# Query and key slots turned by a DMA transpose instead of TensorE transposes, in a fused decoder layer

**Profile.** One profiled execution on the slowest core, in us unless ns is written; L12 is line 12 of the kernel. 1 busy time (PEld: TensorE's weight loads), 2 busy tenths in 40 slices (PEclk: granted clock), 3 DMA queues, 4 the chain that ended last, 5 costly groups with the idle time before them and its releaser, 6 DMA issues.

```text
span 792.6 us, 35209 instructions
## 1 busy us (share of the span) xinstructions
PE 704.8 (89%) x14018; PEld 547.6 (69%) x14018; DVE 640.1 (81%) x1724; ACT 621.4 (78%) x1606; POOL 527.2 (67%) x1118
## 2 busy tenths in 40 slices
PE   0468899999999999999999999999999999999863
PEld 0246677777777777777777777777777777777642
DVE  4357888888888888888888888888888888888742
ACT  1447788888888888888888888888888888888631
POOL 5345567776677767777677767767677767766533
PEclk9999999999999999999999999999999999999975
DMA  5223222122222221222221222112121222222100
GB/s 167 59 66 79 35 38 39 34 38 43 38 35 38 41 41 37 35 39 43 38 35 37 42 41 38 34 38 43 37 39 35 41 42 37 35 38 43 26 18 11
DMA packets 167444, 33.52 MB, mean 42 GB/s; under 512 B 142064, under 2 KB 166768, under 8 KB 167280
## 3 DMA queue, kind: packets, MB, share of 16 engines
q1 hardware_dynamic: 166416, 29.73, 19.9%
q10 hardware_dynamic: 864, 1.53, 0.5%
HBM read 10.25 MB, written 4.19 MB: 18 GB/s over the span
## 4 chain that ended last, share of the span: by engine, by line
ACT 36%; PE 21%; issue 20%; DVE 12%; POOL 8%; ACTq 1%; DMA 1%; SPq 0%; DVEq 0%; POOLq 0%
PE psum L777 14%; ACT cross_stacked L538 7%; ACT cross_values L476 6%; PE psum L834 5%; ACT self_values L476 4%; ACT ffn_tanh L521 3%; POOL self_split L374 3%; ACT self_inputsT L447 3%; DVE cross_qk L694 3%; POOL self_split L372 3%; ACT self_slots L462 3%; PE psum L784 3%; DVE self_normed L667 2%; DVE ffn_normed L667 2%; ACT cross_slots L464 2%
## 5 line engine op out<-in xcount | busy, mean ns | idle before, releaser
L411 POOL TENSOR_TENSOR ffn_hidden<-ffn_hidden 128x384 f16<-128x384 f32 x64 | 58.9, 921 | 121.7 <-ACT ffn_hidden L529 121.7
L538 ACT ACTIVATE cross_stacked<-psum 128x1024 f16<-128x1024 f16 x64 | 65.5, 1024 | 56.0 <-PE psum L834 56.0
L701 DVE TENSOR_REDUCE self_neg_max<-psum 128x16 f32<-128x1024 f32 x64 | 78.4, 1225 | 34.2 <-PE psum L777 34.2
L701 DVE TENSOR_REDUCE cross_neg_max<-psum 128x16 f32<-128x1024 f32 x64 | 78.4, 1225 | 11.8 <-PE psum L777 11.2
L538 ACT ACTIVATE self_stacked<-psum 128x1024 f16<-128x1024 f16 x64 | 65.5, 1024 | 22.9 <-PE psum L834 22.9
L512 ACT ACTIVATE cross_probs<-psum 128x1024 f32<-128x1024 f32 x64 | 65.6, 1025 | 2.2 <-PE psum L777 1.9
L713 DVE RECIPROCAL self_inv_sum<-psum 128x128 f32<-128x128 f32 x64 | 60.5, 946 | 7.7 <-PE psum L777 7.7
L512 ACT ACTIVATE self_probs<-psum 128x1024 f32<-128x1024 f32 x64 | 65.9, 1030 | 0.5 <-PE psum L777 0.4
L348 POOL TENSOR_TENSOR rstd<-var_eps,minus_half 128x3 f32<-128x3 f32 x72 | 62.0, 861 | 5.7
L713 DVE RECIPROCAL cross_inv_sum<-psum 128x128 f32<-128x128 f32 x64 | 60.9, 951 | 0.4 <-PE psum L777 0.3
L730 DVE SCALAR_TENSOR_TENSOR ffn_gated<-ffn_tanh,psum 128x384 f32<-128x384 f32 x64 | 35.5, 554 | 28.8 <-ACT ffn_tanh L521 28.8
(11 more groups left out here) (141 smaller groups left out, 2219.9 us busy)
## 6 DMA issues: line engine op xcount, KB each, us to landing
self_key_diag<-self_stacked SPq DMA_DIRECT2D x256, 32.0 KB, 2.0
cross_key_diag<-cross_stacked SPq DMA_DIRECT2D x256, 32.0 KB, 2.0
context<-in_ctx SPq DMA_DIRECT2D x64, 64.0 KB, 2.2
out_x<-x_all SPq DMA_DIRECT2D x64, 64.0 KB, 1.8
x_all<-in_x SPq DMA_DIRECT2D x3, 896.0 KB, 6.3
x_all<-in_x SPq DMA_DIRECT2D x1, 832.0 KB, 11.8
w_int<-in_w_int ACTq DMA_DIRECT2D x1, 576.0 KB, 8.0
c_bfloat<-in_c_bfloat ACTq DMA_DIRECT2D x1, 448.0 KB, 5.5
```

What stands on the lines that cost most here:

```text
L411: pool.tensor_tensor(F.hidden16[:, 1], F.hidden[:], F.hidden16[:, 0], ALU.subtract).then_inc(F.hidden_low, 1)
L538: act.activation(s.stacked[:, p.u].rearrange("p a n -> p (a n)"), s.lin.bitcast(F16), ACT.Copy).then_inc(s.stacked_ready, 1)
L701: dve.tensor_reduce(s.neg_max[:], s.scores.rearrange("p b (h k) -> p (b h) k", k=SEQ), AX.X, ALU.max, negate=True).then_inc(s.max_ready, 1)
```

**Old kernel.**

| | before |
|---|---|
| time, median of 3 runs (lowest to highest) | 796.38 us (795.28 to 796.5) |
| the profiled execution: its time / its span | 794.42 us / 792.6 us |
| TensorE matmul busy | 704.8 us (89%) |
| VectorE busy | 640.1 us (81%) |
| ScalarE busy | 621.4 us (78%) |
| GpSimd busy | 527.2 us (67%) |
| mean granted clock of TensorE | 0.982 |
| DMA queue of the loads, spreads and stores | 29.73 MB, 19.9% of 16 engines' span |

**Reference program.**

```
q, k, v = heads(layernorm(x) @ Wqkv.T)
scores  = rotate(q) @ rotate(k).T / sqrt(8) + decay(|i - j|)     # causal
x = x + merge(softmax(scores) @ v) @ Wo.T
q, k, v = heads(layernorm(x) @ W_q.T + b_q), heads(ctx @ W_k.T + b_k), heads(ctx @ W_v.T + b_v)
x = x + merge(softmax(q @ k.T / sqrt(8)) @ v) @ W_o.T + b_o
h = layernorm(x)
x = x + (silu(h @ w_gate.T) * (h @ w_up.T)) @ w_down.T           # w_* are integers / 127
```

**Modification.** SyncE issues one DMA transpose per attention and pair, from `slots` straight to `stacked`, 128 x 1024 float16 elements, when GpSimd has written the low parts. The 8 transposes on TensorE and ScalarE's copy of 128 x 1024 go. The spread of the keys now waits for the transpose to land, on the same SyncE program. `slots` has two buffers, and ScalarE waits for the transpose of two pairs earlier before it writes one. Where TensorE waited for ScalarE's copy before it used `lin` again, it now waits for the last readers of the projections that stand there. SyncE's store moves ahead of the spread for B.

```diff
--- before.py
+++ after.py
@@ -169,7 +169,7 @@
             s.lin, s.scores = psum[:, bank, :], psum[:, score_bank:score_bank + 2, :]
 
             s.inputsT = sb(f"{n}_inputsT", [128, 2, 2, TOK], F16)
-            s.slots = sb(f"{n}_slots", [128, 2, HEADS, SLOT], F16)
+            s.slots = sb(f"{n}_slots", [128, 2, 2, HEADS, SLOT], F16)
             s.stacked = sb(f"{n}_stacked", [128, 2, 2, GROUPS * TOK], F16)
             s.key_diag = sb(f"{n}_key_diag", [128, 2, 2 * GROUPS, 4, SEQ], F16)
             s.values = sb(f"{n}_values", [128, 2, 8, 4, 2 * DH])
@@ -187,8 +187,7 @@
             s.high_ready = sem(f"{n}_high_ready")
             s.values_ready = sem(f"{n}_values_ready")
             s.low_ready = sem(f"{n}_low_ready")
-            s.slots_turned = sem(f"{n}_slots_turned")
-            s.stacked_ready = sem(f"{n}_stacked_ready")
+            s.slots_turned = [sem(f"{n}_slots_turned{u}") for u in range(2)]
             s.scores_ready = sem(f"{n}_scores_ready")
             s.max_ready = sem(f"{n}_max_ready")
             s.max_split = sem(f"{n}_max_split")
@@ -289,13 +288,22 @@
                 sp.dma_start(context[:, p.u, :], a["ctx"][p.first * TOK:(p.first + 1) * TOK, :]).then_inc(context_loaded[p.u], 16)
 
             @for_live_pairs
+            def turn_slots(s, p):
+
+                sp.wait_ge(s.low_ready, index(p, 1))
+                if p.first >= 2:
+                    sp.wait_ge(s.scoresT_ready, index(p, -1))
+                sp.dma_start_transpose(s.stacked[:, p.u].rearrange("p a (g t) -> p (a g) t", t=TOK),
+                                       s.slots[:, p.u].rearrange("p a h s -> p (a h s)")).then_inc(s.slots_turned[p.u], 16)
+
+            @for_live_pairs
             def spread_keys(s, p):
 
                 if p.first < 2:
                     sp.wait_ge(s.cleared, 1)
                 if p.first >= 2:
                     sp.wait_ge(s.scoresT_ready, index(p, -1))
-                sp.wait_ge(s.stacked_ready, index(p, 1))
+                sp.wait_ge(s.slots_turned[p.u], half_count(p, 16))
                 for h in range(4):
                     rows = slice(SLOT * h, SLOT * (h + 1))
                     sp.dma_start(s.key_diag[rows, p.u, :, h, :], s.stacked[rows, p.u, 1, :].rearrange("p (n k) -> p n k", k=SEQ)).then_inc(s.diag_ready[p.u], 16)
@@ -314,9 +322,11 @@
             def step(at):
 
                 load_context(at(2))
+                turn_slots(A, at(1))
                 spread_keys(A, at(1))
+                turn_slots(B, at(3))
+                store(at(8))
                 spread_keys(B, at(3))
-                store(at(8))
 
             run(step, {n + 1: (lambda n=n: load_rest(n)) for n in range(4)})
             sp.wait_ge(stored, 16 * PAIRS)
@@ -361,8 +371,8 @@
             @for_live_pairs
             def split_low(p):
                 pool.wait_ge(A.high_ready, index(p, 1))
-                pool.tensor_tensor(A.slots[:, 0, :, 16:24], rot[:, 0], A.slots[:, 0, :, 0:8], ALU.subtract)
-                pool.tensor_tensor(A.slots[:, 1, :, 8:16], rot[:, 1], A.slots[:, 1, :, 0:8], ALU.subtract).then_inc(A.low_ready, 1)
+                pool.tensor_tensor(A.slots[:, p.u, 0, :, 16:24], rot[:, 0], A.slots[:, p.u, 0, :, 0:8], ALU.subtract)
+                pool.tensor_tensor(A.slots[:, p.u, 1, :, 8:16], rot[:, 1], A.slots[:, p.u, 1, :, 0:8], ALU.subtract).then_inc(A.low_ready, 1)
 
             def split_input(n, source, turned, p):
 
@@ -402,8 +412,8 @@
             @for_live_pairs
             def cross_low(p):
                 pool.wait_ge(B.high_ready, index(p, 1))
-                pool.tensor_tensor(B.slots[:, 0, :, 16:24], cross_qk[:, 0], B.slots[:, 0, :, 0:8], ALU.subtract)
-                pool.tensor_tensor(B.slots[:, 1, :, 8:16], cross_qk[:, 1], B.slots[:, 1, :, 0:8], ALU.subtract).then_inc(B.low_ready, 1)
+                pool.tensor_tensor(B.slots[:, p.u, 0, :, 16:24], cross_qk[:, 0], B.slots[:, p.u, 0, :, 0:8], ALU.subtract)
+                pool.tensor_tensor(B.slots[:, p.u, 1, :, 8:16], cross_qk[:, 1], B.slots[:, p.u, 1, :, 0:8], ALU.subtract).then_inc(B.low_ready, 1)
 
             @for_live_pairs
             def hidden_low(p):
@@ -456,13 +466,14 @@
                 act.wait_ge(F.input_turned, index(p, 1))
                 act.activation(F.inputT[:].rearrange("p a t -> p (a t)"), F.gate[:, 0:TOK].bitcast(F16), ACT.Copy).then_inc(F.inputT_ready, 1)
 
-            def high_parts(s, q, k):
-
-
-                act.activation(s.slots[:, 0, :, 0:16].rearrange("p h (r d) -> p h r d", d=DH),
+            def high_parts(s, q, k, p):
+
+                if p.first >= 2:
+                    act.wait_ge(s.slots_turned[p.u], half_count(p, 16, -1))
+                act.activation(s.slots[:, p.u, 0, :, 0:16].rearrange("p h (r d) -> p h r d", d=DH),
                                q.unsqueeze(2).broadcast_to([128, HEADS, 2, DH]), ACT.Copy)
-                act.activation(s.slots[:, 1, :, 0:8], k, ACT.Copy)
-                act.activation(s.slots[:, 1, :, 16:24], k, ACT.Copy).then_inc(s.high_ready, 1)
+                act.activation(s.slots[:, p.u, 1, :, 0:8], k, ACT.Copy)
+                act.activation(s.slots[:, p.u, 1, :, 16:24], k, ACT.Copy).then_inc(s.high_ready, 1)
 
             @for_live_pairs
             def take_values(s, p):
@@ -485,7 +496,7 @@
             @for_live_pairs
             def self_high(p):
                 act.wait_ge(A.rotated, index(p, 1))
-                high_parts(A, rot[:, 0], rot[:, 1])
+                high_parts(A, rot[:, 0], rot[:, 1], p)
 
             @for_live_pairs
             def cross_values(p):
@@ -495,7 +506,7 @@
             @for_live_pairs
             def cross_high(p):
                 act.wait_ge(cross_qk_ready, index(p, 1))
-                high_parts(B, cross_qk[:, 0], cross_qk[:, 1])
+                high_parts(B, cross_qk[:, 0], cross_qk[:, 1], p)
 
             @for_live_pairs
             def take_shift(s, p):
@@ -527,15 +538,6 @@
                 if p.first >= 1:
                     act.wait_ge(F.down_ready, index(p))
                 act.activation(F.hidden16[:, 0], F.hidden[:], ACT.Copy).then_inc(F.hidden_high, 1)
-
-            @for_live_pairs
-            def take_stacked(s, p):
-                act.wait_ge(s.slots_turned, index(p, 1))
-
-                if p.first >= 2:
-                    act.wait_ge(s.scoresT_ready, index(p, -1))
-                    act.wait_ge(s.diag_ready[p.u], half_count(p, 64, -1))
-                act.activation(s.stacked[:, p.u].rearrange("p a n -> p (a n)"), s.lin.bitcast(F16), ACT.Copy).then_inc(s.stacked_ready, 1)
 
             def step(at):
 
@@ -545,7 +547,6 @@
                 self_values(at(1))
                 ffn_tanh(at(8))
                 take_shift(A, at(2))
-                take_stacked(A, at(1))
                 turn_cross_in(at(3))
                 exponent(A, at(2))
                 hidden_high(at(8))
@@ -553,7 +554,6 @@
                 cross_values(at(3))
                 turn_self_in(at(0))
                 take_shift(B, at(4))
-                take_stacked(B, at(3))
 
             run(step, {LAG_CROSS: lambda: act.wait_ge(cross_cleared, 1)})
 
@@ -590,13 +590,15 @@
             done(dve.tensor_scalar(decay[:], decay[:], MAX_DECAY, 1 / SCORE_SCALE, ALU.min, ALU.mult))
             done(dve.tensor_scalar(decay[:], decay[:], kpos, None, ALU.mult))
             dve.wait_ge(self_slots_cleared, 1)
-            dve.memset(A.slots[:, 0, :, 24:27], 1.0)
-            k1, k2, k3 = (A.slots[:, 1, :, n] for n in (24, 25, 26))
+            dve.memset(A.slots[:, 0, 0, :, 24:27], 1.0)
+            dve.memset(A.slots[:, 1, 0, :, 24:27], 1.0)
+            k1, k2, k3 = (A.slots[:, 0, 1, :, n] for n in (24, 25, 26))
             done(dve.tensor_copy(k1, decay[:]))
             done(dve.tensor_tensor(decay_rest[:, 0], decay[:], k1, ALU.subtract))
             done(dve.tensor_copy(k2, decay_rest[:, 0]))
             done(dve.tensor_tensor(decay_rest[:, 1], decay_rest[:, 0], k2, ALU.subtract))
-            dve.tensor_copy(k3, decay_rest[:, 1])
+            done(dve.tensor_copy(k3, decay_rest[:, 1]))
+            dve.tensor_copy(A.slots[:, 1, 1, :, 24:27], A.slots[:, 0, 1, :, 24:27])
             def split_weights(w16, w):
 
                 done(dve.tensor_scalar(w16[:, 0], w, W_SCALE, None, ALU.mult))
@@ -788,7 +790,8 @@
             def turn_self(p):
                 pe.wait_ge(split_done[0], index(p, 1))
                 if p.first >= 1:
-                    pe.wait_ge(A.stacked_ready, index(p))
+                    pe.wait_ge(A.rotated_a, index(p))
+                    pe.wait_ge(A.values_ready, index(p))
                 turn_parts(A.lin, 0, split[0]).then_inc(A.inputs_turned, 1)
 
             @for_live_pairs
@@ -796,7 +799,8 @@
                 pe.wait_ge(split_done[1], index(p, 1))
                 pe.wait_ge(split_done[3], index(p, 1))
                 if p.first >= 1:
-                    pe.wait_ge(B.stacked_ready, index(p))
+                    pe.wait_ge(cross_qk_ready, index(p))
```

(15 more changed lines are left out.)

**Effect.** The kernel now needs 17.8% more time.

The changed kernel takes 938.31 us (932.32 to 942.34, four runs) against 795.83 us (median of four runs): a ratio of 1.1782, 95% interval 1.1747 to 1.1816, or 142 us more. The profiled execution took 942.34 us, its span is 940.5 us.

The account below looks back on a forecast made before the run. SyncE's in-order loop was taken to bound the kernel: 2 x 4 + 5.5 = 13.5 us a step, 2.4 us more than 11.14, about 150 us over 64 steps, giving 945 us, range 800 to 1080 us.

Parts of the forecast that it names:

- SyncE's loop is 2 L + 5.5 us a step, L being the time from issue to landing, and it sets the pace once L is over 2.8 us: SyncE, in order each step: two transpose landings plus 5.5 us of spreads and context load, against a step of 11.14 us.
- L is about 4 us: Each DMA transpose on SyncE: issue to landing estimated at 4 us, between loads of 2.2 us (64 KB) and 6.1 us (256 KB).
- The transposes and the copy come off the chain, 1.5 us a step: Cross slots, mid-kernel: 8 TensorE transposes (0.46 us) and ScalarE's copy (1.02 us) leave the chain, 1.5 us of a step.
- the strongest rival: Transpose lands as fast as a 64 KB load; SyncE's loop is 9.9 us, kernel about 735 us; faster was given 0.14.
- The chain through the score matmuls has room for such an L: Score matmuls: their chain spans several steps and can absorb a landing of about 4 us, so SyncE sets the pace.

**Why the prediction was right.**

**The main cause** is that the transposes put two waits for a DMA's landing into SyncE's program, which works in order, and that this program became longer than a step. With nothing of the old work taken away, two added transposes of spare tiles that nobody waits for left the kernel at 797.2 us (796.1 without them); with SyncE waiting for each of them ahead of the spread it took 946.9 us. The changed kernel takes 938.3 us. So the wait alone makes up the loss. Before the change SyncE had time over in each step: it waited 313 us in all for ScalarE's copies. After it, it waits 219 us for landings, and its round is the step, 13.33 us against 11.14.

**SyncE's loop is 2 L + 5.5 us a step, L being the time from issue to landing, and it sets the pace once L is over 2.8 us**: right. L is 3.1 us in the median, over that bound, and in the chain of waits of the changed kernel 81% of the span is SyncE's issues and DMAs in flight. With the self slots left to TensorE and ScalarE one L leaves the loop, and the kernel took 784.5 us. With the context load moved under the landing of the self transpose it took 895.4 us, 0.67 us less for each step, as that issue is 0.60 us long.

**L is about 4 us**: the term that was mis-sized. It had been put between a 64 KB load (2.2 us) and a 256 KB load of the crowded start (6.1 us). The 128 x 1024 transpose takes 3.1 us in the median; in the mean of the 64 steps it takes 3.6 us for the self slots and 3.2 us for the cross slots, as some landings take up to 5.2 us. Two landings so make 6.8 us and not 8, 1.2 us less than was put. The rest of the loop takes 6.6 us and not 5.5, 1.1 us more: in the mean the two spreads take 5.6 us where a step of the trace before had 5.1, the context load's issue 0.73 us where it had 0.43 (the median is now 0.60), and the gaps between pieces, put at nothing, 0.3 us. These two errors nearly cancel, so that the sum came out at 13.5 us against 13.33 measured is luck. The mechanism was the right one. A round without any stretched issue or landing is 12.3 us, the 11.67 us seen where the context load is hidden and its 0.65. The last 1.0 us is issues and landings that now and then take longer, as the context load did with 1.77 us. The kernel before shows such issues too (a store of 1.35 us), but there SyncE had time over. In a loop of one engine each of them counts. What stretches them was not tried.

**The transposes and the copy come off the chain, 1.5 us a step**: right as a reading of the chain before, but worth little. While SyncE sets the pace it is worth next to nothing: with the TensorE transposes and ScalarE copies still in and SyncE waiting, 946.9 us, without them 938.3 us. Where SyncE does not set the pace, with only the cross slots turned by DMA, the kernel took 784.5 us: the cross half, with the second buffer and the store's new place that go with it, brought 11.5 us, 0.18 of the 1.48 us per step. The 0.46 and 1.02 us came off, but the way from written slots to turned slots is now 3.1 us through the DMA where it was 2.5 us through TensorE and ScalarE (one step of the trace before, 409.15 to 411.68 us), and in the chain between 200 and 600 us the share of TensorE's matmuls rose from 12% to 25%. That these two took the rest of the gain is read from the trace and was not tested. So the forecast of the strongest rival, about 735 us for a transpose that lands in time, looks too low; no run here has both attentions on the DMA with SyncE free, with the transposes issued from another engine's program for instance, so this stays open.

**The rival, a transpose that lands as fast as a plain 64 KB load,** did not come about: 3.1 against 2.2 us. The Trainium skill, "Advanced Engine Details and Errata", X-Bar Transpose (TRN2), has transposing DMAs as fast as regular ones. No run here moves the same 256 KB by a plain DMA in mid-kernel, so the trace does not contradict it as a rate; but the transpose's issue alone holds SyncE for 1.27 us against 0.60 us for a plain one.

**The chain through the score matmuls has room for such an L**: right as far as the changed kernel can show it. In the changed kernel SyncE waits 36 us in all for slots that are not yet written, 23 us of it in one wait, and 219 us for landings: the engines that write the slots run ahead of it. How much room is left was not measured.

**TensorE's clock** is a companion and not the cause: between 200 and 600 us the granted clock was 1.00, the 2.4 GHz level throughout, before, and 0.91 in the mean after, so at times the 1.2 GHz level, while TensorE stood idle for 106 us (of the whole span) ahead of the self score matmuls, waiting for the spread keys. The kernel before with two spare transposes per step that SyncE waits for had 0.96 there and still took 946.9 us, longer than the changed kernel.

**What to carry to other kernels.**

Moving work from a busy engine to a DMA moves a landing time into the program of whoever waits for it. If a second DMA must follow the first, and one in-order queue issues both, add up that queue's round: every landing it waits for, plus every issue, against the step; work taken off the other engines does not enter that sum. The Trainium skill, "DMA: Bandwidth & Descriptors", Rules for kernel authors, has a DMA issued early, compute done meanwhile, and its semaphore waited for late. The runs agree, here for work of SyncE's own: the context load, issued between the self transpose and the wait for it, made the step 0.67 us shorter. But look at what stands ahead of the moved piece and who needs it first: the same load, put between the cross transpose and the wait for that, took the changed kernel from 938.3 to 1021.7 us, as it then stood behind a wait for the cross slots, and GpSimd's next step stood behind the load.

**What the runs showed of the hardware.**

A DMA transpose of 128 x 1024 float16 from SBUF to SBUF holds SyncE's queue for 1.27 us and lands 3.1 us after its issue begins, 3.1 to 3.3 us where nobody waited for it (medians). Two more DMAs of this kind per step, which raise the moved bytes from 33.52 to 67.10 MB and the packets from 167,444 to 302,614, cost a kernel that does not wait for them 0.1% (797.2 against 796.1 us).
